# A late row of input sums, split nine and three matmuls over the two gaps of a loop body

**Profiler page.** One profiled execution on the slowest core, in us unless ns is written; L12 is line 12 of the kernel. 1 busy time (PEld: TensorE's weight loads), 2 busy tenths in 40 slices (PEclk: granted clock), 3 DMA queues, 4 the chain that ended last, 5 costly groups with the idle time before them and its releaser, 6 DMA issues.

```text
span 464.3 us, 37349 instructions; the slowest of 8 cores (462.4 to 464.3 us)
## 1 busy us (share of the span) xinstructions
PE 410.1 (88%) x14672; PEld 399.3 (86%) x14672; DVE 429.8 (93%) x3429; ACT 295.8 (64%) x2043; POOL 221.5 (48%) x914
## 2 busy tenths in 40 slices
PE   0797898999999999999998899888998889888894
PEld 0687888999999999999998889888998889888894
DVE  2868999999999999999999999999999999999996
ACT  2786656666666666666666666666666666666663
POOL 0004664554455445545545555455555455454552
PEclk9998999999999999999999999999999999999996
DMA  7980000000000000000000000000000000000000
GB/s 135 333 261 4 6 6 0 6 13 1 2 1 13 1 1 1 1 13 1 1 1 5 13 1 1 1 13 1 1 1 12 1 1 1 1 13 1 1 1 13
DMA packets 5839, 10.27 MB, mean 22 GB/s; under 512 B 896, under 2 KB 1920, under 8 KB 5760
## 3 DMA queue, kind: packets, MB, share of 16 engines
q1 hardware_dynamic: 5760, 9.47, 7.1%
HBM read 8.42 MB, written 1.05 MB: 20 GB/s over the span
## 4 chain that ended last, share of the span: by engine, by line
PE 76%; DVE 10%; ACT 4%; SPq 3%; issue 3%; DMA 3%; POOL 0%; POOLq 0%; DVEq 0%
PE cur L287 43%; PE rn_b L263 11%; PE rn_b L261 11%; PE z_b L261 5%; PE z_b L263 5%; PE x_b L231 3%; SPq L215 3%; DVE part L623 3%; ACT mov L442 3%; DMA whh_raw<-in_w_hh 3%; DVE q L623 2%; DVE lin L623 1%; DVE mov L703 1%; DVE z L623 1%; DVE base L623 0%
## 5 line engine op out<-in xcount | busy, mean ns | idle before, releaser
L287 PE MATMUL cur<-mov,cpl_lo 128*128 128x32 f16 x4096 | 143.3, 177 | 34.7 <-ACT mov L442 33.0
L287 PEld LDWEIGHTS cur<-mov,cpl_lo 128*128 128x128 f16 x4096 | 122.3, 96 | 40.8 <-ACT mov L442 38.5
L287 PE MATMUL cur<-mov,cpl_hi 128*128 128x32 f16 x4096 | 147.0, 177 | 1.2 <-DVE mov L703 1.2
L287 PEld LDWEIGHTS cur<-mov,cpl_hi 128*128 128x128 f16 x4096 | 125.7, 96 | 2.1 <-DVE mov L703 1.7
L261 PE MATMUL rn_b<-hmov,whh_lo 128*128 128x32 f16 x2048 | 118.4, 176 | 0.0
L263 PE MATMUL rn_b<-hmov,whh_hi 128*128 128x32 f16 x2048 | 118.4, 176 | 0.0
L442 ACT ACTIVATE mov<-q 128x16 f16<-128x16 f32 x384 | 79.7, 208 | 51.9 <-DVE q L623 51.9
L261 PEld LDWEIGHTS rn_b<-hmov,whh_lo 128*128 128x128 f16 x2048 | 108.4, 96 | 0.0
L263 PEld LDWEIGHTS rn_b<-hmov,whh_hi 128*128 128x128 f16 x2048 | 108.2, 95 | 0.0
L703 DVE TENSOR_TENSOR mov<-t,mov 128x16 f16<-128x16 f32 x512 | 91.3, 178 | 5.7
L623 DVE SCALAR_TENSOR_TENSOR part<-cur,base 128x16 f32<-128x16 f32 x512 | 86.4, 174 | 7.2 <-PE cur L287 6.7
(11 more groups left out here) (80 smaller groups left out, 808.0 us busy)
## 6 DMA issues: line engine op xcount, KB each, us to landing
wih_raw<-in_w_ih SPq DMA_DIRECT2D x12, 256.0 KB, 9.0
whh_raw<-in_w_hh SPq DMA_DIRECT2D x12, 256.0 KB, 9.7
xr<-in_x SPq DMA_DIRECT2D x2, 512.0 KB, 10.0
cpl_raw<-in_coupling SPq DMA_DIRECT2D x4, 256.0 KB, 11.7
out<-y SPq DMA_DIRECT2D x8, 128.0 KB, 2.0
vecs<-in_vecs SPq DMA_DIRECT2D x1, 14.0 KB, 1.9
h<-in_cond SPq DMA_DIRECT2D x1, 16.0 KB, 7.6
```

The lines of the kernel that those rows point to most:

```text
L287: return nc.tensor.matmul(slot[:, cols], wp[:, k, m * P:(m + 1) * P], t[:, k, cols], start=start, stop=False, skip_group_check=True)
```

**Timings so far.**

| what | before |
|---|---|
| time, median of 3 runs | 466.3 us (465.46 to 466.37) |
| the profiled execution's own time | 466.04 us |
| its span, slowest core | 464.3 us (other cores from 462.4) |
| PE busy | 410.1 us, 88% |
| DVE busy | 429.8 us, 93% |
| ACT busy | 295.8 us, 64% |
| share of PE in the chain that ended last | 76% |
| the twelve late rows | from 90.7 us to 239.8 us of the span |

**Task.**

```python
def cell(h, x):                      # GRU, D = 512
    gi = x @ W_ih + b_ih             # the "input side"
    gh = h @ W_hh + b_hh
    r, z = sigmoid(i_r + h_r), sigmoid(i_z + h_z)
    n = tanh(i_n + r * h_n)
    return (1 - z) * n + z * h
x = x + scan(cell, cond, x)
# FitzHugh-Nagumo, one RK4 step per time step, N = 512
dq = q - q**3 / 3 - p + drive + tanh(q) @ coupling.T + bias
dp = EPSILON * (q + ALPHA - BETA * p)
x = x + scan(rk4_step, (cond, cond), x)
```

**Change tried.** The first three feature tiles of a late row (nine matmuls) stay in the gap inside the body; the fourth (three matmuls) is done behind the last stage of the body. The row's semaphore is raised once, after the twelfth matmul, and ScalarE copies the row out one time step later.

```diff
-            def input_row(out_cols, half, w_hi, w_lo, start, cols=slice(0, CX)):
+            def input_row(out_cols, half, w_hi, w_lo, start, cols=slice(0, CX), features=range(KC)):
 
-                for k in range(KC):
+                for k in features:
                     hi, lo = xhi[:, half, k, cols], xlo[:, half, k, cols]
                     for e, (wp, xp) in enumerate(((w_hi(k), hi), (w_hi(k), lo), (w_lo(k), hi))):
                         last = nc.tensor.matmul(out_cols, wp, xp, start=start and k == e == 0, stop=False, skip_group_check=True)
-                last.then_inc(gi_sum, 1)
+                if k == KC - 1:
+                    last.then_inc(gi_sum, 1)
...
-            def late_input_row(m):
+            def late_input_row(m, features):
 
-                pe.wait_ge(x1lo_done, KC)
+                if 0 in features:
+                    pe.wait_ge(x1lo_done, KC)
                 input_row(x_b[0][:, 0:CX], 1, lambda k: wih[0][:, k, bass.ds(m * P, P)],
-                          lambda k: wih[1][:, k, bass.ds(m * P, P)], True)
+                          lambda k: wih[1][:, k, bass.ds(m * P, P)], True, features=features)
...
                 if input_row_of is not None:
-                    late_input_row(input_row_of)
+                    late_input_row(input_row_of, range(KC - 1))
                 stage(4, 1)
                 candidate_sums(2)
                 to_third(5, 1)
+                if input_row_of is not None:
+                    late_input_row(input_row_of, [KC - 1])
                 forget(2, 8)
...
-                m, late = divmod(t - ROWS_FROM - 1, UNROLL)
+                m, late = divmod(t - ROWS_FROM - 2, UNROLL)
                 if 0 <= m < MG and not late:
                     late_input_gates(m)
```

**Effect.** Run time went down by 0.63%.

The kernel takes 462.97 us (median of 6 runs, 462.28 to 464.71) against 466.34 us before (465.46 to 466.95): the medians are 3.4 us apart. The ratio is estimated as 0.9937, with a 95% interval of [0.9923, 0.9951], which is 2.3 to 3.6 us less. The profiled execution took 462.28 us; its span is 460.4 us, beside 464.3 us in the trace of before.

A forecast was written before the change was run, and what follows sets the result against it. TensorE's own work was taken to bound the middle gap and a latency the body's end, with VectorE the next limit. 466.3 - 4.0 + 0.6 = 462.9 us, range 462.0 to 465.0.

The forecast's parts named there:

- The middle gap gives 0.33 us a body: Middle gap of a body: three of twelve matmuls leave the path, 0.33 us less in each of twelve bodies, 4.0 us.
- The three matmuls are hidden at the end: Body's end: the three moved matmuls, 0.33 us, go into 0.60 us of TensorE idle time before the restart.
- The loop's turn (three semaphore decrements, counter, branch) costs 0.1 us in all: Body's end: the loop's branch now comes behind the three matmuls; another 0.1 us in all taken off the gain.
- Up to 0.1 us per body: Body's end: what the later branch may cost per body, ending about level with TensorE's restart.
- the branch would end 0.25 to 0.35 us later: Body's end: branch end moves from about 152.06 to near 152.3 to 152.4, level with the restart at 152.37.
- VectorE gives back 0.5 us: VectorE, the next limit, busy 12.7 us of either body: 0.5 us taken off for bodies where it gives some back.
- Nine matmuls cost just what an empty gap costs: Middle gap: nine matmuls left there take 0.99 us, the same as an empty gap, 0.76 + 0.23 us.
- ScalarE's copy of the row fits at its new place: Stage after the end gap: ScalarE's 0.47 us reading of the row fits into 0.86 us idle before the next tanh.
- The way to the other side: Loop's end: branch waits for added matmuls to drain, then holds TensorE 0.4 us more per body; 467 us; slower given 0.05.

**Why the prediction was right.**

The main cause: in the middle gap TensorE's own matmuls were the path, with no wait under them, so each of the three that left shortened it by its whole 0.11 us; at the body's end TensorE was waiting for the tanh anyway. From the row's start to the end of the stage behind it, the chain fell from 2.12 us to 1.78 us. With the three matmuls left out altogether and nine in the middle a body took 13.09 us, against 13.42 us before and 13.16 us with the change: 0.33 us gained in the middle, 0.07 us given back at the end. Twelve bodies make 3.1 of the 3.4 us; the rest lies outside these bodies, and no run shows its cause.

- The middle gap gives 0.33 us a body, 4.0 us in all: this held (0.34 us by the chain, 0.33 us by the body with the three matmuls left out).
- The three matmuls are hidden at the end: they are. With one semaphore decrement moved away from the loop's turn and the three matmuls in place, a body took the same 13.09 us as without them.
- The loop's turn (three semaphore decrements, counter, branch) costs 0.1 us in all: mis-sized, the step that failed most. "Up to 0.1 us per body" was named beside it, and 0.07 us in each of twelve bodies is what it costs, 0.8 to 0.9 us. That the branch would end 0.25 to 0.35 us later, level with the old restart, was about right: it ends 0.25 us later. But the way from its end to the first weight load was taken as nothing, and it is 0.113 us (0.12 at the turn shown: 97.71 to 97.83). The restart moved by 0.11 us, and 0.04 us of that came back: the stage that starts later no longer waits for its second products (0.96 us in the chain instead of 1.03). With a fourth decrement in the turn the kernel was 1.8 us slower; with one decrement fewer the restart was back at 0.05 us behind the tanh.
- VectorE gives back 0.5 us: nothing of that was seen. It has 12.70 us of work in a body of 13.15 us as in one of 13.43 us. Bodies without a row run at a median of 12.94 us (120 intervals), with 12.72 us of VectorE's work in one of 13.05 us, so VectorE allows still shorter ones.
- The two errors, 0.5 us too much and 0.8 us too little, leave 0.3 us between them, and the 0.3 us from outside the bodies, which no term foresaw, made up for them. With the terms as measured the sum is 463.2 us; that 462.9 us met the measured 462.97 us so closely was luck.
- Nine matmuls cost just what an empty gap costs, 0.99 us: wrong, though the sum did not rest on it. The empty gap was read as 0.76 us between the last issue and the restart, plus 1.03 - 0.80 = 0.23 us by which the next stage is stretched. But TensorE is idle for only 0.60 us there, and 0.15 us were counted twice: a chain piece that begins behind a wait is longer by about that much even when the stage meets no wait inside (0.95 us with the row split six and six, behind its late turn). So the stretch is 0.08 us, the empty gap costs 1.63 us with its stage, and nine matmuls cost 1.78 us with theirs, 0.15 us more. That is why a split of six and six took 13.25 us a body and not 13.4 to 13.5: it won 0.15 us in the middle against the 0.24 us that its later turn cost.
- ScalarE's copy of the row fits at its new place: it does, and its move alone changed nothing (ratio 1.0001 [0.9990, 1.0012]).
- The way to the other side, a branch that starts only once the added matmuls have drained and then holds TensorE 0.4 us more per body, did not come about. The turn does hold TensorE, but for 0.07 us, and it does not wait for the drain: with one decrement moved away the branch starts 0.16 us ahead of the end of the last added matmul.

**What to carry to other kernels.**

Filler work between dependent stages is free only up to the length of the wait, and what is over that length is paid in full: read the wait from a gap without filler and move the excess to one. At a loop's end the wait covers the sequencer's own turn as well (counter, branch, semaphore resets), so idle time of the engine there is not all room: here 0.33 us of matmuls put into 0.60 us of idle time still cost 0.07 us, as they made the turn 0.25 us later. Take bookkeeping out of the turn first: one decrement moved to where TensorE was busy anyway won back all that the filler had cost (a body of 13.09 us with the three matmuls in place).

**What the runs showed of the hardware.**

- A semaphore decrement on TensorE's queue is recorded with 51 ns but takes 0.15 us of the sequencer: three in a row start at 96.931, 97.082 and 97.232 us, and a fourth moved the restart by 0.15 us (0.907 to 1.055 us behind the last stage's last weight load, medians). The Trainium skill, Perfetto Trace Analysis, section "Sequencer-only Instruction (DRAIN, etc)", says that the profile reports only the execution of such an instruction, and that its semaphore push comes after the reported end and ahead of the next decode; the 0.10 us between reported end and next start fits that.
- The branch of the loop with the late rows is reported with 207 to 233 ns each time it goes back, and with 76 or 83 ns the last time, when it does not (all cores, before and after). The Trainium skill, Advanced Engine Details and Errata, section "Control Flow Timing", gives about 108 ns for a compare-and-branch; the branch that goes back measures about twice that, and the measurement decides here. Where nothing else holds it, the first weight load comes another 0.113 us later (median).
- The kernels met two granted clocks in the loop, on different chips. From the trace of the changed kernel with one decrement moved out of the turn, first its window of 92 to 170 us, then the late row in its chain there:

```profile
92.00:170.00 78.00, 76.82 (x2730) 73.76 (x2727) 74.65 (x624) 51.16 (x372) 39.74 (x166) 0.81 0.02 5
```

```profile
156.72 1.19 PE x_b L231 x9
157.91 0.80 PE cur L289 x32
```

  At 0.81 the nine late matmuls took 1.19 us against 0.99 us at 1.00, 0.132 us each instead of 0.110, while the stage of 32 matmuls with 32 columns took 0.80 us at both. So in the loop the clock is paid by the wide matmuls of the row alone: twelve took 1.58 us in the kernel before with only ScalarE's copy moved, seven of its bodies were about 13.69 instead of 13.42 us, and 7 x 0.26 = 1.8 us is about what that chip was slower with the kernel before (468.0 against 466.3 us). It is neither of the clock's two levels of 1.2 and 2.4 GHz. The Trainium skill, TensorE: Matmul & The Clock Gate, section "Seeing it yourself", describes a peak-current limiter that takes a whole die to 13/16 of 2.4 GHz; the value agrees, but not the rest, and the measurement decides: with the row split six and six, cores 4 and 5 stood at 1.00 from 92 to 180 us while cores 6 and 7 of the same die stood at 0.81. From 190 to 240 us all eight cores stood at 1.00, with the same loop still running.
